# Sliding half tiles for the scores, a fourth far value, and work moved between VectorE, GpSimd and ScalarE

### Which function is being tuned?

```
m[i, i] = True;  m[i, i - 2**k] = True for every 2**k <= i
qkv = layernorm(x) @ W_qkv + b_qkv
attn = softmax(where(m, q @ k.T * 64**-0.5, -inf)) @ v
x = x + attn @ W_proj + b_proj
s = layernorm(x) @ Win + bin                       # 1024 -> 64
g = einsum(relu(s[..., None] * W1 + b1), W2) + b2  # 64 x 16 hidden
x = x + g @ Wout + bout
```

### What does the change do?

- The scores are made per half tile: each window of 64 queries meets 128 keys that end with the window's own 64. The first window's keys straddle two tiles, so K is kept with 64 spare columns in front of its ring (`k_round` copies them at the wrap), and `mix_v` builds by DMA a V tile of the same span. Scores of a pair of heads are two matmuls of 128 columns. Two pairs make one step, in 8 steps per chunk.
- In `pm` each head has 192 columns, 64 of them a zero gap between the windows, so that a window's weights are 128 columns wide.
- Distance 128 no longer lies in the span and becomes a fourth far value.
- All far products but the last of a tile are multiplied and added up on VectorE over all 16 heads at once; the last is GpSimd's (`far_product`).
- V is kept with the columns of two heads interleaved (and W_v permuted on the host to match); matmuls that read it step by 2 elements.
- From chunk 2 the first normalisation, and the second one but for the last tiles, are ScalarE activations.
- The ring of K has 4 chunks instead of 5.

```diff
-FAR = (1024, 512, 256)
+FAR = (1024, 512, 256, 128)
+def on_vector(t):
+    return len(far_of(t)) - (len(far_of(t)) > 1)
...
+            def mix_v(t):
+                if not mixed(t):
+                    return
+                sp.wait_ge(m_ve, 2 * t + 2)
...
+                sp.dma_start(vmix[0:64, m0:m0 + VA_W],
+                             vaug[64:128, vslot(t - 1):vslot(t - 1) + VA_W]).then_inc(m_vm[t % TPC], 16)
+                sp.dma_start(vmix[64:128, m0:m0 + VA_W],
+                             vaug[0:64, vslot(t):vslot(t) + VA_W]).then_inc(m_vm[t % TPC], 16)
...
-                for g in range(4):
-                    w0 = g * 4 * SLOT
-                    pool.tensor_mul(far_set(t, j, w0, 4 * SLOT), vaug[:, v0 + w0:v0 + w0 + 4 * SLOT],
-                                    view(sct, (t % TPC) * 48 + j * 16 + 4 * g, (1, 4), (0, SLOT))).then_inc(m_fv)
+            def far_product(t):
...
+                v0 = vslot(t - far_of(t)[-1] // 128)
+                for g in range(4):
+                    w0 = g * 2 * PSLOT
+                    pool.tensor_mul(by_pair(tmp, PROD_P + w0, 2), by_pair(vaug, v0 + w0, 2),
+                                    chance(t, n - 1, 2, 4 * g)).then_inc(m_fp)
...
+            def far_mul(t, j):
...
+                dst = by_pair(tmp, PROD if j else (t % TPC) * VA_W)
+                dve.tensor_tensor(dst, by_pair(vaug, vslot(t - offs[j] // 128)), chance(t, j),
+                                  OP.mult).then_inc(m_fv)
+            def far_sum(t, j):
...
+                dve.tensor_tensor(acc, acc, tmp[:, PROD:PROD + VA_W], OP.add).then_inc(m_fv)
...
-                dve.tensor_tensor(pm[:, p0:p0 + w], pm[:, p0:p0 + w], mask[:, 0:w], OP.min).then_inc(m_mask)
+                p = view(pm, (d % 2) * STEP_W, (192, 4), (128, 2), (1, 64))
+                dve.tensor_tensor(p, p, view(mask, ..., (1, 64)), OP.min).then_inc(m_mask)
...
+            def ln1_norm(c, i):
...
+                act.activation(xn1[:, i * C:(i + 1) * C], x_tile(c, i), AF.Identity, bias=nb1[:, i:i + 1],
+                               scale=rs1[:, i:i + 1]).then_inc(m_n1)
...
-                for d in range(nd):
-                    k0 = kcol(hp, t - d)
-                    m = pe.matmul(psc[s % 2][:, d * 256:(d + 1) * 256], kT[:, k0:k0 + 128], qZ[:, z0:z0 + 256],
-                                  start=(d == 0), stop=(d == nd - 1))
+                for pp in range(2):
+                    own = kcol(hp0 + pp, t)
+                    z0 = (t % TPC) * NDC * 256 + (hp0 + pp) * 256
+                    for w in range(2):
+                        k0 = own - 64 if w == 0 and mixed(t) else own
+                        m = pe.matmul(view(psc[d % 2], pp * 256 + w * 64, (128, 2), (1, 64)),
+                                      kT[:, k0:k0 + 128], view(qZ, z0 + w * 64, (128, 2), (1, 64)),
+                                      start=(pp == 0 and w == 0), stop=(pp == 1 and w == 1))
...
+                for w in (1, 0):
...
+                    for h in range(h0, h0 + 4):
+                        o0 = (h // HPB) * 512 + (h % HPB) * SLOT
+                        p0 = (d % 2) * STEP_W + (h - h0) * 192 + w * 64
+                        v0 = (h // 2) * PSLOT + h % 2
+                        values = view(vmix, (t % TPC) * VA_W + v0, (2, SLOT)) if w == 0 and mixed(t) else \
+                            view(vaug, vslot(t) + v0, (2, SLOT))
+                        m = pe.matmul(po[:, o0:o0 + SLOT], pm[:, p0:p0 + 128], values,
...
-            n = min(2 if t < NTL - 2 else 3, len(far_of(t)))
+                sets = [(t % TPC) * VA_W]
+                if len(far_of(t)) > 1:
+                    pe.wait_ge(m_fp, FARP[t + 1])
+                    sets.append(PROD_P)
+                for f in sets:
```

More of the change, by code:

```diff
@@ L21 @@
 SLOT = 66
+PSLOT = 2 * SLOT
 VA_W = H * SLOT
@@ L55, in far_of, with far_units, far_ops, far_muls_done @@
     return [o for o in FAR if qg_of(t) * 128 >= o]
-FARS = [sum(len(far_of(u)) for u in range(t)) for t in range(NTL + 1)]
-FART = [sum(len(far_of(u)) > 0 for u in range(t)) for t in range(NTL + 1)]
-FARV = [sum(len(far_of(u)) + (len(far_of(u)) == 3 and u < NTL - 2) for u in range(t)) for t in range(NTL + 1)]
+FART = [sum(len(far_of(u)) > 0 for u in range(t)) for t in range(NTL + 1)]
+def far_units(c):
+    t0, t1 = TPC * c, TPC * c + 1
+    order = [(t0, 1024), (t1, 1024), (t0, 512), (t0, 256), (t0, 128), (t1, 512), (t1, 256), (t1, 128)]
+    return [(t, far_of(t).index(o)) for t, o in order if o in far_of(t)]
+UNITS = [u for c in range(NIDX) for u in far_units(c)]
+UNITNO = {u: k for k, u in enumerate(UNITS)}
+FARS = [sum(len(far_of(u)) for u in range(t)) for t in range(NTL + 1)]
+def on_vector(t):
+    return len(far_of(t)) - (len(far_of(t)) > 1)
+def far_ops(t):
+    n = on_vector(t)
+    return 2 * n - 1 if n else 0
+FARV = [sum(far_ops(u) for u in range(t)) for t in range(NTL + 1)]
+FARP = [sum(4 * (len(far_of(u)) > 1) for u in range(t)) for t in range(NTL + 1)]
+def far_muls_done(t, j):
+    return FARV[t] + max(2 * j, 1)
+def far_all_muls(t):
+    return far_muls_done(t, on_vector(t) - 1) if far_of(t) else FARV[t]
+def rounds(c):
+    return sum(u % KRING == 0 and mixed(TPC * u) for u in range(c + 1))
+def mixed(t):
+    return qg_of(t) > 0
+MIXED = [sum(mixed(u) for u in range(i, t, TPC)) for t in range(NTL + TPC) for i in (t % TPC,)]
 def pool_jobs():
@@ L102, in build_program @@
     d_col = din("columns", [128, 50])
-    d_mask = din("mask", [128, 512])
+    d_mask = din("mask", [128, 192])
     d_ident = din("ident", [128, 128])
@@ L126, in build_program @@
         col = sbt("s_col", 50, F32)
-        mask = sbt("s_mask", 512, BF16)
+        mask = sbt("s_mask", 192, BF16)
         ident = sbt("s_ident", 128, BF16)
-        eye = sbt("s_eye", 128, BF16)
         bo = sbt("s_bo", 2, BF16)
@@ L154, in build_program @@
         mv1 = sbt("s_mv1", TPC * 2, F32)
-        lv1 = sbt("s_lv1", TPC, F32)
-        rs1 = sbt("s_rs1", TPC, F32)
+        rows = sbt("s_ln", 8 * TPC, F32)
+        lv1, rs1, nm1, nb1, lv2, rs2, nm2, nb2 = (rows[:, k * TPC:(k + 1) * TPC] for k in range(8))
         bs2 = sbt("s_bs2", TPC * 12, F32)
         mv2 = sbt("s_mv2", TPC * 2, F32)
-        lv2 = sbt("s_lv2", TPC, F32)
-        rs2 = sbt("s_rs2", TPC, F32)
         po = st.enter_context(nc.psum_tensor("p_o", [128, 3 * 512], F32))
@@ L332, in _ @@
                 if ahead:
-                    for i in range(TPC):
-                        x1_t(n + 2, i)
+                    x1_t(n + 2, 0)
+                mix_v(TPC * (n + 1))
+                if ahead:
+                    x1_t(n + 2, 1)
                 pad_q(n + 1, 1)
@@ L455, in pad_first, with far_qk @@
                 op.then_inc(m_pad)
[L457 to L460 removed]
+            def far_qk(c, o, i):
+                t = TPC * c + i
+                if o not in far_of(t):
                     return
[L462 removed]
+                e, u = UNITNO[(t, far_of(t).index(o))], t - o // 128
                 dve.wait_ge(m_qe, 8 * (t // TPC) + 8)
@@ new lines, in far_qk_first @@
+            def far_qk_first():
+                dve.wait_ge(m_ke, 8)
+                z0 = NDC * 256
+                for k in range(2):
+                    p = slice(64 * k, 64 * k + 64)
+                    q = qZ[p, z0:z0 + NDC * 256].rearrange("p (d z q) -> p d z q", d=NDC, z=2)[:, :, k, :]
+                    keys = kT[p, :].rearrange("p (d w) -> p d w", d=NDC)[:, :, 64:192]
+                    op = dve.tensor_mul(ebuf[p, 0:C].rearrange("p (d q) -> p d q", d=NDC), q, keys)
+                op.then_inc(m_e)
@@ new lines, in k_round @@
+            def k_round(c):
+                dve.wait_ge(m_ke, 8 * c + 8)
+                dve.tensor_copy(view(kT, 0, (KROW, NDC), (1, 64)),
+                                view(kT, kcol(0, TPC * c + 1) + 64, (KROW, NDC), (1, 64))).then_inc(m_kr)
+            def far_mul(t, j):
+                offs = far_of(t)
+                if j >= on_vector(t):
+                    return
+                if j == 0:
+                    dve.wait_ge(m_fx, FART[t + 1])
+                    if FART[t - 1]:
+                        dve.wait_ge(m_fa, FART[t - 1])
+                if j and FARV[t] + 2 * j - 2:
+                    dve.wait_ge(m_fv, FARV[t] + (2 * j - 1 if j > 1 else 0))
+                dst = by_pair(tmp, PROD if j else (t % TPC) * VA_W)
+                dve.tensor_tensor(dst, by_pair(vaug, vslot(t - offs[j] // 128)), chance(t, j),
+                                  OP.mult).then_inc(m_fv)
@@ new lines, in far_sum, with mask_p @@
+            def far_sum(t, j):
+                if j >= on_vector(t):
+                    return
+                dve.wait_ge(m_fv, far_muls_done(t, j))
+                acc = tmp[:, (t % TPC) * VA_W:(t % TPC) * VA_W + VA_W]
+                dve.tensor_tensor(acc, acc, tmp[:, PROD:PROD + VA_W], OP.add).then_inc(m_fv)
+            def mask_p(d):
+                p = view(pm, (d % 2) * STEP_W, (192, 4), (128, 2), (1, 64))
+                dve.wait_ge(m_exp, d + 1)
```

(152 more changed lines are left out.)

327 lines of the change are left out of this document (171 added, 156 removed).

### What does the profiler show before the change?

How to read it: one execution, slowest core, us unless ns; L and a number is a source line. 1 busy time by engine, 2 the same in 40 slices (tenths; PEclk the granted TensorE clock), 3 DMA queues, 4 the chain that set the end, 5 groups by cost and what they waited for, 6 DMA issues and landing times.

```text
span 673.8 us, 18495 instructions; the slowest of 8 cores (670.8 to 673.8 us)
## 1 busy us (share of the span) xinstructions
PE 635.6 (94%) x5978; PEld 445.1 (66%) x5978; DVE 486.7 (72%) x816; ACT 379.3 (56%) x897; POOL 344.0 (51%) x469
## 2 busy tenths in 40 slices
PE   1999699999999999999999999999999999999895
PEld 1685276676767777676767667676767767676453
DVE  4314558787786978889686767677687978886876
ACT  2254255747475665647565575757565574746544
POOL 4000344355276685869764041427356585989500
PEclk9999899999999999999999999999999999999996
DMA  8999922544444353354545446354544444433323
GB/s 183 169 166 202 161 48 49 97 125 80 157 81 144 91 96 121 71 156 80 141 95 95 142 97 140 70 152 95 158 80 116 106 60 147 96 95 48 87 57 141
DMA packets 142188, 75.74 MB, mean 112 GB/s; under 512 B 129359, under 2 KB 129487, under 8 KB 142096
## 3 DMA queue, kind: packets, MB, share of 16 engines
q1 hardware_dynamic: 136368, 65.58, 41.1%
q0 software_dynamic: 5728, 8.98, 8.9%
HBM read 35.29 MB, written 16.78 MB: 77 GB/s over the span
## 4 chain that ended last, share of the span: by engine, by line
PE 73%; DMA 10%; DVE 6%; issue 4%; another core or an unknown queue 3%; ACT 3%; SPq 1%; POOL 1%; DVEq 0%; ACTq 0%; POOLq 0%
PE p_job L936 27%; PE p_job L1029 13%; PE p_job L952 12%; DMA s_wqkv<-wqkv 7%; PE p_sc L970 7%; PE p_o L990 4%; PE p_o L1020 3%; DVE s_ebuf L467 3%; DMA s_oT<-s_obuf 3%; PE p_job L1101 2%; PE p_o L1009 2%; ACT s_pm L719 1%; PE p_job L1066 1%; PE p_job L1084 1%
## 5 line engine op out<-in xcount | busy, mean ns | idle before, releaser
L404 POOL TENSOR_TENSOR s_tmp<-s_vaug,s_sct 128x264 bf16<-128x264 bf16 x248 | 166.8, 706 | 180.7 <-PE p_o L1020 179.1
L936 PE MATMUL p_job<-s_xT,s_wqkv 128*128 128x256 bf16 x2048 | 242.6, 273 | 0.9 <-ACT s_qT L692 0.7
L475 DVE TENSOR_TENSOR s_pm<-s_pm,s_mask 128x512 bf16<-128x512 bf16 (+1 forms) x256 | 141.0, 552 | 122.3 <-ACT s_pm L719 120.7
L936 PEld LDWEIGHTS p_job<-s_xT,s_wqkv 128*128 128x128 bf16 x2048 | 194.7, 98 | 25.5 <-issue 2.3
L719 ACT ACTIVATE s_pm<-p_sc 128x512 bf16<-128x512 f32 (+1 forms) x256 | 147.8, 581 | 61.2 <-PE p_o L990 47.1
L381 POOL TENSOR_TENSOR s_x<-s_x,s_bpb 128x256 f32<-128x256 f32 x128 | 103.1, 839 | 107.3 <-DVE s_bpb L580 69.1
L952 PE MATMUL p_job<-s_wqkv,s_xT 128*128 128x512 bf16 x512 | 120.7, 379 | 1.0 <-DVE s_x L513 0.9
L1029 PE MATMUL p_job<-s_wproj,s_oT 128*128 128x512 bf16 x480 | 114.7, 382 | 4.4 <-DMA s_oT<-s_obuf 4.4
L970 PE MATMUL p_sc<-s_qZ,s_kT 128*128 128x256 bf16 x496 | 95.9, 273 | 1.2 <-ACT s_pm L719 1.1
L692 ACT ACTIVATE s_qT<-p_job,s_col 128x256 bf16<-128x256 f32 x128 | 53.6, 470 | 68.8 <-PE p_job L936 66.9
L952 PEld LDWEIGHTS p_job<-s_wqkv,s_xT 128*128 128x128 bf16 x512 | 46.9, 97 | 47.5 <-issue 1.6
(11 more groups left out here) (113 smaller groups left out, 515.4 us busy)
## 6 DMA issues: line engine op xcount, KB each, us to landing
s_x<-x SPq DMA_DIRECT2D x32, 512.0 KB, 3.9
y<-s_x SPq DMA_DIRECT2D x31, 512.0 KB, 3.1
s_qZ<-s_qT SPq DMA_DIRECT2D x60, 128.0 KB, 2.9
s_wqkv<-wqkv POOLq DMA_DIRECT2D x3, 2048.0 KB, 34.8
s_wproj<-wproj POOLq DMA_DIRECT2D x1, 2048.0 KB, 64.7
s_xT<-s_xn SPq DMA_TRANSPOSE x59, 3.1
s_bpb<-bproj SPq DMA_DIRECT2D x1, 512.0 KB, 15.8
y<-s_x SPq DMA_DIRECT2D x2, 256.0 KB, 2.1
```

The lines of the kernel that those rows point to most:

```text
L404: pool.tensor_mul(far_set(t, j, w0, 4 * SLOT), vaug[:, v0 + w0:v0 + w0 + 4 * SLOT], view(sct, (t % TPC) * 48 + j * 16 + 4 * g, (1, 4), (0, ...
L475: dve.tensor_tensor(pm[:, p0:p0 + w], pm[:, p0:p0 + w], mask[:, 0:w], OP.min).then_inc(m_mask)
L936: t = pe.matmul(b[:, k * CH:(k + 1) * CH], wqkv[:, w:w + 128], xT[:, x0:x0 + CH], start=(k == 0 and d == 0), stop=(k == 1 and d == NDC - 1))
```

### How fast was the old version?

| | before |
|---|---|
| median of three runs | 679.04 us (675.51 to 774.03) |
| profiled execution, span of the slowest core | 673.8 us |
| spans of the eight cores | 670.8 to 673.8 us |
| TensorE busy | 635.6 us (94%), clock 0.984 to 0.992 of full speed |
| VectorE busy | 486.7 us (72%), 816 instructions |
| ScalarE busy | 379.3 us (56%), 897 instructions |
| GpSimd busy | 344.0 us (51%), 469 instructions |

### Faster or slower?

New time over old: 1.087, so slower.

| | before | after |
|---|---|---|
| median | 678.55 us | 736.75 us (735.11 to 737.35) |
| ratio, after to before | | 1.087 (95% interval 1.084 to 1.090) |
| profiled execution, slowest core | 673.8 us | 735.8 us |
| TensorE busy | 635.6 us | 631.7 us |
| TensorE without work (span less busy) | 38.2 us | 104.1 us |

What follows compares the result with a forecast made beforehand. TensorE was taken as the bound: scores save 26 us, value matmuls, far units and additions add 1, 8 and 4, net 13 less. Mask waits and larger steps about cancel, giving 665 us, likely 650 to 682.

Steps and rivals of the forecast that it cites:

- That TensorE's work bounds the kernel, and that the sum is made of matmuls first: Steady chunks: TensorE is busy 39.5 to 39.8 of 40 us, VectorE 28.9 to 33.5, so time is summed from matmuls first.
- That the matmuls save a net 13 us: TensorE: scores 26 us less; value matmuls 1, far units 8 and additions 4 us more; net 13 us less.
- two pairs of heads: Score matmuls on TensorE: 496 become 512 of half the columns, 53 to 27 us, 26 us less.
- 240 more far matmuls: Distance 128 on TensorE: 30 more far units of 8 small matmuls, 8 us more at 18.7 us for 544.
- four value matmuls: Value matmuls on TensorE: four of 66 columns take 0.13 us; their number grows by 32, 1 us more.
- The sets of additions: TensorE's additions: from 49 to 58 sets of three matmuls, at about 0.45 us a set, 4 us more.
- That ScalarE trades exps for normalisations and stays near 60%: ScalarE: gives up exps, takes on normalisations, and its busy share stays near 60%.
- That VectorE stays near 34 us of a full chunk, no bound but with little room: VectorE: near 34 us of a 38 us chunk; a few microseconds of mask waits possible in fullest chunks and tail.
- That fewer and larger steps give the waits back: Step loop: fewer, larger steps give back about as much as the few microseconds of waits for masks.
- The way to the slower side: VectorE products at 1.17 us throughout, or stepped V slowing TensorE's reads: about 695 us; chance of over 2% slower 0.13.

### Why was the prediction wrong?

The main cause of the 8.7% is that the normalisations of x were moved into ScalarE's queue, ahead of work that TensorE waits for within a microsecond or two. Moved alone, in the kernel before, they took it from 677.0 to 744.8 us (ratio 1.101). Moved back alone, in the changed kernel, they took the ratio from 1.087 to 1.058; moved back together with two changes of order (SyncE's transpose of the attention's output ahead of two DMAs and a store, VectorE's division of the even tile one step earlier), from 1.087 to 1.026, 695.8 us. So the move by itself is enough for more than the whole loss, but in the changed kernel undoing it gives a third back, and two thirds with the two orders mended. The two orders were not mended together with the normalisations left on ScalarE, so how those two thirds divide is not shown. What is left over the kernel before lies mostly in the chunks with all four far distances.

- **That TensorE's work bounds the kernel, and that the sum is made of matmuls first.** This was true of the kernel before and is the step that failed for the one after: the sum had no term for other engines' results coming late by the order of their queues. TensorE's busy time hardly changed (635.6 and 631.7 us in the profiles), and its time without work went from 38.2 to 104.1 us. Before, it was busy 98% or more of nearly every chunk of the loop, and that share did not tell how close behind the other engines' results came.
- **That the matmuls save a net 13 us.** The parts held but for one: two pairs of heads take 0.23 us where one pair took 0.22, 240 more far matmuls raised that group from 18.7 to 26.4 us, and four value matmuls still take 0.13 us. The sets of additions were misread: there were 54 before and not 49 (five were written to other tiles and stand in other rows), so they grow by four, 2 us and not 4 by the pace that was used. With the normalisations moved back and the two orders mended, the two chunks with three distances took 38.2 and 38.5 us where they had taken 39.0, and the last full chunk of the loop, which has no x ahead to normalise, 35.7 where it had taken 37.8. So 0.5 to 2 us a chunk is there to be had where nothing stops TensorE; no kernel here kept it over the whole.
- **That ScalarE trades exps for normalisations and stays near 60%.** Its share came near (55%), and share was the wrong thing to look at. A normalisation took 1.24 us on ScalarE, with two small operations beside it, against 0.82 and 0.86 us in the mean on VectorE once moved back, and it stood ahead of the copy that frees a PSUM bank (12.9 us of TensorE's waits), of the hidden layer (9.2 us) and of SyncE's queue (most of 18.4 us). With the normalisations back on VectorE the first two waits were gone and the third was 3.1 us.
- **That VectorE stays near 34 us of a full chunk, no bound but with little room.** The amount was 31 us, and cutting its new far products and sums to an eighth of their columns gave only 10 to 12 us (725.1 us). But its order was not looked at: statistics and a second far product had been put ahead of the division of the even tile, which TensorE waits for 16.4 us. With the normalisations back, the two orders mended and VectorE busy 33.5 to 34.9 us a full chunk, five full chunks stayed 1.3 to 2.5 us longer than before. TensorE then waited 15.7 us for far products of q and k, and an estimated 5 of the 10.5 us lay in a lower clock of TensorE, so the far work's own share of the time is argued and not isolated.
- **SyncE was left out altogether.** The mixed V's two DMAs stand ahead of the transpose of the output, which was issued 1.4 to 3.6 us after its data were ready. Put first, it took the kernel to 733.5 us by itself, some 2 us that are not clear of noise, as 11 us of the stop moved on to the division.
- **That fewer and larger steps give the waits back.** Beside the move of the normalisations alone (1.101) the whole change (1.087) does stand better, with half as many exps, but that is 1.4 points of the 10, and nothing here separates the larger steps from the rest of the change.
- **The way to the slower side** was named as VectorE's products at their contended pace, or a slow stepped V, at 695 us. Neither made the result. The products took 0.77 us in the mean, the stepped V cost nothing, and the kernel was 42 us slower than even this path. That it came to 695.8 us with the normalisations and the two orders mended is a coincidence: VectorE was busy under 35 us of a full chunk there, not over 38.

The Trainium skill, Perfetto Trace Analysis, section "Optimizing Scalar/DVE Operations", says that offloading work to ScalarE may make sense if VectorE is saturated. Its condition did not hold here: VectorE was busy 72% before, and unloading it by moving 56 normalisations cost 68 us.

### What carries over to other kernels?

Where all engines run fixed, interleaved orders, a busy share says nothing on what an added operation costs; ask what stands behind it in its queue and how soon the bounding engine needs that. A light chunk and a full one, cut from the same trace, tell the cost of an order (both grow) from that of work that only the full one has. And mend stops together: three mended one at a time gave some 20, 2 and 6 us, and together 41, as a single one hands part of its time to the next.

### What did the runs show of the hardware?

- TensorE's clock fell after some stops. With the normalisations back on VectorE, TensorE stood still for 1.99 us before 280.85 and for 1.41 us before 290.29; then the granted clock was 0.50, the lower of its levels (1.2 of 2.4 GHz):

```profile
290.00:291.00 1.00, 0.51 (x9) 0.48 (x11) 0.90 (x3) 1.00 (x3) 1.00 (x2) 0.78 0.61 122
291.00:292.00 1.00, 1.00 (x3) 0.29 (x2) 0.86 (x2) 0.09 (x1) 0.41 (x1) 0.50 0.63 140
```

  Nine chunks of that kernel's slowest core have a mean clock of 0.96, that is 4% of some 41 us or 1.6 us each, about 15 us in all by estimate; the kernel before has none between its first and its last chunk on its slowest core. So its gain over the changed kernel (20 us) was held down, and such stops cost more than their length. The total of the stops does not decide it: the changed kernel has more time without work and one such chunk, and so has the kernel before with only the normalisations moved. What about a stop brings the clock down is not shown here.
- VectorE's bf16 product of two tensors took 0.69 us for 1024 elements alone and 1.21 us beside GpSimd; an f32 addition of half as many elements, with one operand in PSUM, took 0.68 us. The Trainium skill, VectorE: DVE Perf Modes, section "Mode 2×_1P — pack two bf16 into one 32-bit read", has two results a cycle for 16-bit operands of step 1; the trace agrees, and the new products with a chance broadcast over pairs of columns keep that pace too (two of 1056 elements in 1.33 us).
- A V with a step of two bf16 elements cost TensorE nothing (four matmuls in 0.13 us). The Trainium skill, SBUF — State Buffer, section "Door 1: The DMA port swizzle (why `[64,N]` ≈ `[32,N]`)", has SBUF lines of 16 bytes within which steps of up to 8 bf16 are free; the trace agrees for this step.
